# Two attention layers on one core: key copies, projections and a normalisation moved to other units of the pass

### Which function is being tuned?

```python
x = layernorm(x + attn0(x))      # x is 8 batches x 256 tokens x 128, 16 heads of 8
x = layernorm(x + moe0(x))       # 8 experts
x = layernorm(x + attn1(x))      # keys and values come from a latent of width 32
x = layernorm(x + moe1(x))       # 16 experts, top 4

def attn0(x):
    q, k, v = x @ Wq.T + bq, x @ Wk.T + bk, x @ Wv.T + bv
    q, k = rope(q), rope(k)
    attn = softmax(einsum('bqhd,bkhd->bhqk', q, k) / sqrt(8))
    return einsum('bhqk,bkhd->bqhd', attn, v) @ Wo.T + bo

def attn1(x):
    latent = x @ Wl + bl
    q, k, v = x @ Wq + bq, latent @ Wk + bk, latent @ Wv + bv
    return softmax(q k^T * SCALE) v @ Wo + bo     # no rope
```

### What was edited?

It moves work between units; no operation is added or left out.

- The copy of the second half of a batch's keys (ACT and DVE) stood behind unit 15 of the pass before. It now stands in the pass of its own batch: on ACT in unit 0, on DVE in unit 1 behind the maxima.
- The projections of batch i+2 stood in units 3 and 5 (first layer) and 4 and 6 (second). They now stand in units 4 and 9, and 5 and 9; the latent of the second layer moves from unit 2 to 3. In the second layer's first pass they stand in 8 and 10.
- The normalisation of the first half of a batch's output (`norm(.., 0)`) stood in unit 15, ahead of the negated maxima. It now stands in unit 2 of the next pass.
- The output product moves from unit 9 to 10, the residual sum from 10 to 11 and its statistics from 11 to 12.
- The rotation of queries and keys (`rope`, POOL) waits for each half of a projection by itself in every batch.

```diff
+        def front_at(lay, i):
+            if lay == 1 and isinstance(i, int) and i == 0:
+                return 6, (8, 10)
+            return 3, (4 + lay, 9)
...
         def rope(engine, lay, b, par):
-            halves = isinstance(b, int) and g == 0
-            if not halves:
-                engine.wait_ge(qkv_ready, 2 * g + 2)
...
             for t in range(2):
-                if halves:
-                    engine.wait_ge(qkv_ready, t + 1)
+                engine.wait_ge(qkv_ready, 2 * g + t + 1)
...  (tensor engine)
-                        if u == 2 + late and lay == 1:
+                        if u == latent_at and lay == 1:
                             front_latent(lay, i + 2, par)
-                        if u == 3 + lay + late:
-                            front_proj(lay, i + 2, par, 0)
-                        if u == 5 + lay + late:
-                            front_proj(lay, i + 2, par, 1)
+                        if u in tile_at_unit:
+                            front_proj(lay, i + 2, par, tile_at_unit.index(u))
...
-                    if u == 9 and tail_on:
+                    if u == 10 and tail_on:
                         pe.wait_ge(ox_ready, g - 1)
...  (scalar engine; lat_evac and front_evac move like the products)
+                    if u == 0 and mx_on and not (isinstance(i, int) and i == 0):
+                        keys_evac(lay, i, par, 1)
...
-                if front_on:
-                    keys_evac(lay, i + 1, nxt, 1)
...  (vector engine)
+                    if u == 1 and mx_on and not (isinstance(i, int) and i == 0):
+                        keys_evac(lay, i, par, 1)
+                    if u == 2 and tail_on:
+                        norm(lay, i - 2, 0)
...
-                    if u == 10 and tail_on:
+                    if u == 11 and tail_on:
                         dve.wait_ge(pj_done, g - 1)
...
-                    if u == 11 and tail_on:
+                    if u == 12 and tail_on:
...
-                    if u == 15 and soft_on:
-                        norm(lay, i - 1, 0)
...
-                if front_on:
-                    keys_evac(lay, i + 1, nxt, 1)
```

More of the change, by code:

```diff
@@ L885, in pe_iteration @@
                         join_turn(1 + u // 2)
-                    late = 4 if joined else 0
+                    latent_at, tile_at_unit = front_at(lay, i)
                     if front_on and not (isinstance(i, int) and i > NB - 3):
-                        if u == 2 + late and lay == 1:
+                        if u == latent_at and lay == 1:
                             front_latent(lay, i + 2, par)
-                        if u == 3 + lay + late:
-                            front_proj(lay, i + 2, par, 0)
-                        if u == 5 + lay + late:
-                            front_proj(lay, i + 2, par, 1)
+                        if u in tile_at_unit:
+                            front_proj(lay, i + 2, par, tile_at_unit.index(u))
                     if u == 3 and tail_on:
@@ L1280, in act_iteration @@
                         join_evac(3)
-                    late = 4 if joined else 0
+                    latent_at, tile_at_unit = front_at(lay, i)
                     proj_on = front_on and not (isinstance(i, int) and i > NB - 3)
-                    if u == 2 + late and proj_on and lay == 1:
+                    if u == latent_at and proj_on and lay == 1:
                         lat_evac(i + 2)
[L1285 to L1288, removed]
+                    if proj_on and u in tile_at_unit:
+                        front_evac(lay, i + 2, par, tile_at_unit.index(u))
                     if u == 7 and tail_on:
@@ L1576, in tail_after @@
             def tail_after(lay, i, u):
-                if i == NB and u == 11:
+                if i == NB and u == 12:
                     tail_evac(lay, 1)
@@ L1593, in tail_after @@
                         choice_ties(0, 0, 2)
-                if i == NB + 1 and u == 11:
+                if i == NB + 1 and u == 12:
                     tail_variance(lay, 2)
```

### Where does the old version spend its time?

How to read it: one execution, slowest core, us unless ns; L and a number is a source line. 1 busy time by engine, 2 the same in 40 slices (tenths; PEclk the granted TensorE clock), 3 DMA queues, 4 the chain that set the end, 5 groups by cost and what they waited for, 6 DMA issues and landing times.

```text
span 740.9 us, 16830 instructions
## 1 busy us (share of the span) xinstructions
PE 579.5 (78%) x4599; PEld 391.7 (53%) x4600; DVE 484.1 (65%) x1717; ACT 418.0 (56%) x1103; POOL 359.4 (49%) x463
## 2 busy tenths in 40 slices
PE   5689999998314992889999998825888988889880
PEld 2234444445203881434555544514788888778880
DVE  6668888884675325676777787686655555555446
ACT  1257777776101661546778776512666666666663
POOL 4755555205002674650222231643677777777760
PEclk9989999999655996578999999956999999999995
DMA  5520350001100135084040000104454444544563
GB/s 167 151 66 8 83 171 0 1 1 45 18 0 19 47 41 184 15 236 122 8 123 0 0 1 1 45 15 134 149 170 159 156 157 160 169 160 156 171 231 113
DMA packets 66212, 67.63 MB, mean 91 GB/s; under 512 B 17350, under 2 KB 47103, under 8 KB 65634
## 3 DMA queue, kind: packets, MB, share of 16 engines
q1 hardware_dynamic: 57618, 53.04, 22.3%
q0 software_dynamic: 8544, 13.98, 7.5%
HBM read 31.36 MB, written 13.25 MB: 60 GB/s over the span
## 4 chain that ended last, share of the span: by engine, by line
PE 39%; DVE 23%; issue 17%; DMA 8%; POOL 7%; SPq 3%; DVEq 2%; ACT 2%; POOLq 0%; ACTq 0%
PE bank L812 8%; PE bank L828 6%; PE bank L845 5%; DVE mx L1468 5%; PE bank L1140 4%; DMA parts<-rt,idx_s 4%; PE bank L1162 3%; POOL prob L719 3%; DMA prob<-xs,idx_g 2%; DVE KB L1513 2%; POOL parts L738 2%; DVE passed L1663 2%; PE bank L980 2%; PE bank L968 1%; POOL rstd L679 1%
## 5 line engine op out<-in xcount | busy, mean ns | idle before, releaser
L1468 DVE TENSOR_REDUCE mx<-bank 128x2 f32<-128x512 f32 x256 | 170.4, 687 | 65.8 <-PE bank L812 63.2
L1267 ACT ACTIVATE prob<-bank 128x512 f32<-128x512 f32 x256 | 145.8, 601 | 46.4 <-PE bank L828 38.3
L719 POOL DMA_INDIRECT prob<-xs,idx_g x96 | 93.2, 971 | 86.1 <-DVE idx_g L1881 44.4
L812 PE MATMUL bank<-KB,QT 128*128 128x512 f16 x256 | 104.3, 415 | 20.4 <-DVE mx L1468 15.0
L1162 PE MATMUL bank<-W,XT 128*128 (+1 forms) x768 | 108.2, 284 | 15.2 <-issue 14.0
L1380 ACT ACTIVATE XT<-bank,prob 128x128 f32<-128x128 f32 x320 | 91.5, 369 | 48.8 <-PE bank L1140 48.2
L1162 PEld LDWEIGHTS bank<-W,XT 128*128 128x128 f32 x768 | 93.2, 191 | 20.9 <-issue 18.7
L828 PE MATMUL bank<-QT,KB 128*128 128x256 f16 x512 | 95.6, 280 | 2.3 <-ACT QT L1259 1.4
L738 POOL DMA_INDIRECT parts<-rt,idx_s x80 | 80.0, 1000 | 27.4 <-issue 18.9
L1140 PE MATMUL bank<-rt,prob 128*128 128x128 f32 x640 | 87.5, 281 | 0.0
L845 PE MATMUL bank<-prob,vaug 128*32 128x256 f32 x1024 | 80.6, 392 | 0.2
(11 more groups left out here) (271 smaller groups left out, 936.4 us busy)
## 6 DMA issues: line engine op xcount, KB each, us to landing
prob<-W SPq DMA_DIRECT2D x80, 258.0 KB
W<-in_w SPq DMA_DIRECT2D x48, 256.0 KB, 3.6
sum<-zero SPq DMA_DIRECT2D x3, 1024.0 KB, 8.8
xr<-XT SPq DMA_DIRECT2D x12, 128.0 KB, 2.1
xs<-X SPq DMA_DIRECT2D x2, 768.0 KB, 5.1
prob<-xs,idx_g POOLq DMA_INDIRECT x96
parts<-rt,idx_s POOLq DMA_INDIRECT x80, 2.4
XB<-sum SPq DMA_DIRECT2D x1, 1024.0 KB, 5.0
```

The source lines that it names most:

```text
L719: nc.gpsimd.indirect_dma_start(xg[:, q, 0:XW[lay]], None, xs[lay], bass.IndirectOffsetOnAxis(idx_g[:, q:q + 1], 0)).then_inc(gathered[q], 16)
L812: nc.tensor.matmul(bank[S1B[u % 2]][:, :], QT[par][:, j, P * qt:P * qt + P], KB[par][:, j, 2 * qp:2 * qp + 2, :], start=True, stop=True).t ...
L1267: nc.scalar.activation(prob[:, v % 8, :, :], st_bank(i - 1, v)[:, :], ACT.Exp, scale=SCALE).then_inc(exp_done, 1)
L1468: nc.vector.tensor_reduce(m_at, bank[S1B[u % 2]][:, :].rearrange("p (j k) -> p j k", j=2), AX.X, ALU.max).then_inc(s1_used, 1)
```

### What were the times without the change?

| | before |
|---|---|
| median of 3 runs | 739.98 us |
| the profiled execution | 742.76 us, span 740.9 us |
| PE busy | 579.5 us, 78% |
| DVE busy | 484.1 us, 65% |
| ACT busy | 418.0 us, 56% |
| POOL busy | 359.4 us, 49% |
| row maxima, DVE line 1468, 256 times | 170.4 us, 687 ns each |
| copies of keys, DVE line 1513, 64 times | 422 to 431 ns each |

### What was predicted before the run?

PE was taken as nearly full, 17.85 of 18.80 us a pass. Waits of 1.6 us instead of 0.9 cost 3 to 4 us in the first layer, nothing to 1 in the second: 743 us, range 734 to 748.

### Did it help?

Slower: a run takes 0.95% more time than it did.

The changed kernel takes 748.55 us (median of 11 runs, 744.65 to 752.65) against 742.03 us for the kernel before in the same comparison (11 runs). The ratio is 1.0095, 95% interval 1.0068 to 1.0122: slower by just under one per cent, about 7 us.

A forecast was written before the change was run, and what follows sets the result against it.

The forecast's parts named there:

- 0.92 us wait: Where two passes meet, PE's third score product waits 0.92 us for DVE's first maximum; forecast to go or shrink to 0.6.
- At most some 0.95 us a pass can be won: PE is busy 17.85 of 18.80 us in a full pass; over about 12 full passes at most 11 us.
- A new wait of about 1.0 us stands in unit 3: PE's `OT` transposes, ready at 99.5, wait for DVE's normalisation, ending about 100.4 to 100.6; the projection there has moved.
- the wait for the transposed queries: At the pass start, the next `st` product waits some 0.6 us for ACT's copy of the transposed queries.
- About 0.6 us longer in six full passes of the first layer, 3 to 4 us: First layer: each full pass waits 1.6 us instead of 0.9, in six passes, 3 to 4 us in all.
- In the second layer nothing to 1 us in all: Second layer: latent products still stand ahead of the transposes, which start about where they did; nothing to 1 us.
- The way to the other side: Lighter units after 4 let PE make up the new wait, the 0.92 us is gained in most passes; about 733 us.

### Why was the prediction right about the sign and wrong about the size?

The forecast was 743 us, some 3 to 4 us slower, with 734 to 748 as its range; the kernel took 748.55 us against 742.03, 6.5 us slower. Of the 5.5 us between forecast and measurement some 2 have nothing to do with the change: the kernel before stood at 739.98 us in the 3 runs that the forecast started from, and at 742.03 in 11.

**The main cause is the normalisation's new unit.** It stands in unit 2, ahead of transposes in unit 3 that wait for it, since they write the bank that it reads. With everything else of the change kept and only the normalisation put back in unit 15, the kernel took 739.27 us instead of 748.55. It acts in two places.

- In pass 8 of each layer, which has no score products of its own, DVE does it behind the layer norm of the finished batches, which waits 2.77 us for POOL; PE then waits 2.74 us in the first layer and 2.50 in the second. With the normalisation of just that one batch done early, the kernel took 742.82 us, and the trace shows 4.3 us of that in the ends of the two layers.
- In the full passes of the first layer (passes 2 to 5), PE waits 0.59 to 1.10 us for it in unit 3, 0.76 on average, because the projection that stood there has moved to unit 4. With the projections put back alone (normalisation and key copies moved), at most 0.2 us of the wait was left and the pass went from 19.28 to 18.38 us; the kernel took 741.67 us.

**The parts don't add.** Alone they gave -0.88% (key copies), +0.49% (normalisation) and +0.38% (projections with output product, sum and statistics), together nothing; the three at once gave +0.95%. In a full pass of the first layer they gave alone -0.50, -0.42 and +0.11 us, sum -0.81, and together +0.51. Key copy and normalisation relieve the same 0.92 us wait, and moving both gained no more than one (with both moved 18.38 us, with the key copies alone 18.27), and both are then DVE's work ahead of the transposes from which the projection was taken.

Point by point:

- "At most some 0.95 us a pass can be won": nothing measured goes against it. The best pass, with the key copies alone, was 0.50 us shorter. But there are eight full passes in the two layers and not twelve.
- "A new wait of about 1.0 us stands in unit 3", and the wait for the transposed queries is some 0.6 us: the mechanism is right, both waits are there. The second measured 0.52 to 0.62 us. The first was sized too high: 1.10 us in pass 4, but 0.66, 0.59 and 0.67 in the other full passes, and the two together came to 1.3 us a pass where the forecast had 1.6. The method was to add DVE's rows in program order from the last maximum on and set them against PE's rows up to the transposes. Its PE terms as written (free at 98.14, 1.2 us of products, 0.6 us of waiting) give 99.9 and not the 99.5 that it states, and so a wait of 0.5 to 0.7 us; that pass 4 met its 1.0 is in part luck. The Trainium skill ("TensorE: Matmul & The Clock Gate", section "Architectural detail: the array is 16× 32×32, not 1× 128×128") says that ACT's and DVE's queues are strictly first in, first out; the trace agrees, as in pass 8 the normalisation starts at 174.81 us, right behind the layer norm, though what it reads was transposed in the pass before.
- "About 0.6 us longer in six full passes of the first layer, 3 to 4 us": right in direction, and 2.65 us in passes 2 to 7 as measured. The count was wrong: four passes hold the projection that covered the wait, and they grew by 0.51 us each. Passes 6 and 7 hold none before or after, so the wait stands open there for the moved normalisation alone (0.80 and 0.73 us), and they grew by 0.41 and 0.20.
- "In the second layer nothing to 1 us in all": this is the step that failed, and with it a term that the forecast put at nothing without a reason, the ends of both layers. Passes 2 to 7 of the second layer added 1.29 us: 0.17 in each of the four full passes, and 0.42 and 0.21 in passes 6 and 7, where no latent product stands ahead of the transposes. The end of that layer added 3.22 us and the end of the first 1.49. The forecast summed a full pass and multiplied it; it left out the passes in which other work of the same engine stands ahead of the moved operation. The row for it was in the trace before: DVE's 2.77 us wait for POOL at 172.47 us, ahead of unit 2.
- The way to the other side, lighter units that let PE make up the new wait, didn't come about in full passes of the first layer: with the projections spread a pass was 0.50 us longer than with the key copies alone (18.77 against 18.27), even with the normalisation in its old place.

Not foreseen either was the pass before the first full one in the first layer, 1.55 us shorter in the trace. How much of that is the change is open: the granted clock was 0.83 in it before and 1.00 after, and the kernel with one batch normalised early, which is the same as the changed one up to there, took 19.39 us for it at 0.86 instead of 18.77.

Left open: why the clock fell behind some of the 2.5 to 2.7 us waits and not behind others (below), and why PE was busy longer in the second layer's passes with the projections alone moved, which made them 0.46 us longer.

### What carries over to other kernels?

Before an operation is moved later in a pipeline pass, look at what waits for it next on the other engine and at what covers that wait now; moving both the producer and the cover gives back more than the relief. Cost the move in every kind of pass, the first and last ones by themselves: a program-order engine that runs epilogue work there puts that work, and its waits, ahead of the moved operation. Of several moves that relieve one wait take one: here the key copies alone were worth 0.9% (interval 0.5 to 1.3%), and by the medians each further part took from it.

### What did the runs show of the hardware that wasn't expected?

A wait of PE can cost more than its length, through the clock, and the same wait doesn't always do it. In the second layer's pass 8 of the changed kernel PE waited 2.50 us for the normalisation, and in the stretch behind it the granted clock was 0.72 of full speed on average, with the product with the values at 1.04 us and then again at 0.64 us. In the kernel with only that batch normalised early the same stretch has 1.00. Busy time by stretch (PE, PEld, DVE, ACT, POOL, granted clock, DMA share, GB/s), the changed kernel and its PE rows, then the other:
```profile
470.00:476.00 6.00, 5.77 (x43) 3.40 (x42) 1.30 (x4) 3.02 (x7) 4.35 (x6) 0.72 0.11 34
```
```profile
469.72 0.66 PE L860 MATMUL bank<-ident,OT 128*128 128x128 f32 x4 [2.50 <-DVE on L1533]
...
473.26 1.04 PE L847 MATMUL bank<-prob,vaug 128*32 128x256 f32 x8
...
474.56 0.64 PE L847 MATMUL bank<-prob,vaug 128*32 128x256 f32 x8
```
```profile
466.00:472.00 6.00, 5.76 (x63) 3.27 (x61) 2.45 (x7) 2.79 (x6) 4.21 (x7) 1.00 0.16 49
```
With only the normalisation moved the same place fell to 0.53 on average over 6 us. What the wait costs with and without the clock can be read from the second layer's end, here from DVE's layer norm in pass 8 to POOL's second root. In order: the changed kernel with one batch normalised early (no wait), the one with only the projections put back (the wait, 2.51 us, and no fall), the changed kernel itself, and the kernel before with only the normalisation moved:
```profile
463.78:472.13 8.35, 7.29 (x70) 4.10 (x70) 3.96 (x15) 4.91 (x11) 6.48 (x9) 1.00 0.13 40
```
```profile
460.25:470.03 9.78, 7.94 (x78) 4.97 (x78) 4.57 (x18) 5.21 (x11) 6.49 (x10) 1.00 0.26 77
```
```profile
468.12:479.40 11.28, 9.45 (x78) 5.96 (x78) 4.57 (x18) 5.21 (x11) 6.47 (x10) 0.85 0.24 72
```
```profile
463.98:476.01 12.03, 10.43 (x78) 6.70 (x78) 4.58 (x18) 5.31 (x11) 6.46 (x9) 0.72 0.22 67
```
So the wait made the end 1.4 us longer at full clock and 2.9 us longer in the changed kernel, where the clock fell: by this comparison about half of what it lost in this end is the clock. With only the normalisation moved the end was 4.1 us longer than the 7.94 us of the kernel before. The three kernels that have the normalisation in its new unit in pass 8 show six such waits. The clock fell at four of them and not at two (the first layer of the changed kernel and the second of the one with the projections put back). In the ten ends without the wait it didn't fall within 10 us of these transposes. The clock has two levels, 1.2 and 2.4 GHz, here 0.50 and 1.00; a mean between them says that part of the stretch ran at each. The Trainium skill ("TensorE: Matmul & The Clock Gate", section "What's actually happening") describes these two levels and that the lower one is granted after the PE has been idle; four of the six waits here agree with that.

Between the layers the clock came out in one of two ways with no link to a part of the change. The stage from the first gather to the second such transposes of the second layer took 118.5 us before, 118.1 after, 117.7 to 118.1 with the key copies, the normalisation or the projections moved alone, and 113.1 to 113.5 in the three kernels with one thing put back. In one stretch of it the changed kernel and the one with one batch normalised early had:
```profile
318.00:323.00 5.00, 5.00 (x14) 2.10 (x13) 1.98 (x3) 1.05 (x2) 5.00 (x3) 0.50 0.45 110
```
```profile
318.00:323.00 5.00, 4.83 (x21) 2.17 (x21) 3.51 (x7) 1.55 (x5) 4.08 (x2) 0.90 0.58 169
```
The two kernels differ there in nothing but the time at which the work arrives. These are single traces, and whether a kernel always falls on the same side wasn't tested. So 5 us of any one trace can be this, and the cost of each part is therefore read from the lengths of its own passes and ends, beside the medians. Over all runs the median granted clock of the whole kernel was 0.893 before, 0.895 with the change and 0.897 with the normalisation put back, and among the 31 runs of the kernel before 0.01 of it goes with some 2 us, so the medians compared here differ little by it.
